# One empty visit and raw float32 products in the one-tile branch of a cross-attention and expert kernel

## The diff under test

On TensorE the one-tile branch becomes `steps_one`: `hidden_whole` and `outputs_whole` multiply the raw float32 weights by an unsplit copy of the slots (`xs_one`, one tile) and by the unsplit hidden tiles (`hid`, now four buffers). They wait for the weight transfers themselves and for gelu, no longer for the splits. ScalarE and VectorE still split all weights, slots and hidden tiles; ScalarE copies `xs_one` besides. Since raw weights are now read by TensorE, a chunk's buffer is loaded again only once its output products are done (`y_chunk`). The next expert's first hidden products and the turning of the outputs stand once, after the branches, where each branch had its own. Two stages are left: one empty visit with a one-tile load, after the last batch's routing, and the real stage. `results` follows each output copy by itself, the first token list is loaded ahead of chunks 4 and 5, and the loop of six warming products ahead of the first slots runs three times for four.

```diff
--- before.py
+++ after.py
@@ -192,15 +192,16 @@
         y_side = over(ctx, "y_side", [P, KC, CAP])
         gap(ctx, "gap_ctx", 2 * KC * S - 4 * NF * D - KC * CAP)
         xs_in = over(ctx, "xs_in", [TP, NST, D])
-        hid = over(ctx, "hid", [P, 2, CAP])
-        gap(ctx, "gap_v", NS * D - NST * D - 2 * CAP)
+        gap(ctx, "gap_v", NS * D - NST * D)
         hid_hl = over(ctx, "hid_hl", [P, 4, 2, CAP], F32R)
         xs_hl = over(ctx, "xs_hl", [P, 2, KC, CAP], F32R)
         res = over(ctx, "res", [TP, NST, D])
         res_b = over(ctx, "res_b", [TP, NST, D])
         b2_sb = over(ctx, "b2_sb", [TP, 1, D])
-        gap(ctx, "gap_k", 8 * S - (2 * NST + 1) * D)
+        xs_one = over(ctx, "xs_one", [P, KC, TP])
+        gap(ctx, "gap_k", 8 * S - (2 * NST + 1) * D - KC * TP)
         y_sb = over(ctx, "y_sb", [TP, NST, D])
+        hid = over(ctx, "hid", [P, 4, CAP])
 
 
         cst_in, router_in = sem("cst_in"), sem("router_in")
@@ -243,7 +244,7 @@
         w2_in = [sem(f"w2_in{i}") for i in range(4)]
         stored = sem("stored")
         b1_scaled = sem("b1_scaled")
-        xs_turned, xs_hi, xs_lo = sem("xs_turned"), sem("xs_hi"), sem("xs_lo")
+        xs_turned, xs_hi, xs_lo, xs_kept = sem("xs_turned"), sem("xs_hi"), sem("xs_lo"), sem("xs_kept")
         w1_hi, w1_lo, w2_hi, w2_lo = sem("w1_hi"), sem("w1_lo"), sem("w2_hi"), sem("w2_lo")
         h_out, gelu_done, h_hi, h_lo = sem("h_out"), sem("gelu_done"), sem("h_hi"), sem("h_lo")
         y_chunk, y_ready = sem("y_chunk"), sem("y_ready")
@@ -397,6 +398,7 @@
 
                     hold(sp, w1_lo, CH * e + c - 3)
                     hold(sp, w2_lo, CH * e + c - 3)
+                    hold(sp, y_chunk, CH * e + c - 3)
                 sp.dma_start(w1_raw[:, c % 4], w1[e, c]).then_inc(w1_in[c % 4], 16)
                 sp.dma_start(w2_raw[:, c % 4], w2[e, c]).then_inc(w2_in[c % 4], 16)
 
@@ -415,10 +417,10 @@
             sp.dma_start(b1_sb[:], b1).then_inc(b1_in, 16)
             hold(sp, scores_out, NI * B)
             load_bias(0)
+            hold(sp, numbered, 16 + 16 * NT * B)
+            load_tokens(0)
             load_chunk(0, 4)
             load_chunk(0, 5)
-            hold(sp, numbered, 16 + 16 * NT * B)
-            load_tokens(0)
 
             def expert(e, first=False, last=False):
 
@@ -672,17 +674,20 @@
 
                 if not (isinstance(e, int) and e == 0 and c < 2):
                     act.wait_ge(h_out, FT * e + NF * (c - 1))
+                    act.wait_ge(w1_lo, CH * e + c - 1)
                 nc.scalar.copy(w1_hl[:, c % 2, 0], w1_raw[:, c % 4]).then_inc(w1_hi, 1)
 
             def split_w2(e, c):
                 act.wait_ge(w2_in[c % 4], 16 * (2 * e + c // 4 + 1))
                 if not (isinstance(e, int) and e == 0 and c < 2):
                     act.wait_ge(y_chunk, CH * e + c - 1)
+                    act.wait_ge(w2_lo, CH * e + c - 1)
                 nc.scalar.copy(w2_hl[:, c % 2, 0], w2_raw[:, c % 4]).then_inc(w2_hi, 1)
 
             def split_slots(e):
                 for k in range(KC):
                     act.wait_ge(xs_turned, KC * e + k + 1)
+                    nc.scalar.copy(xs_one[:, k, :], ps_h[:, k, 0:TP]).then_inc(xs_kept, 1)
                     nc.scalar.copy(xs_hl[:, 0, k, :], ps_h[:, k, 0:CAP]).then_inc(xs_hi, 1)
 
             def keep_outputs(e):
@@ -695,9 +700,10 @@
 
             def gelu(e, f):
                 act.wait_ge(h_out, FT * e + f + 1)
-                if not (isinstance(e, int) and e == 0 and f < 2):
-                    act.wait_ge(h_lo, FT * e + f - 1)
-                nc.scalar.activation(hid[:, f % 2, :], ps_h[:, f % 4, 0:CAP], ACT.Gelu,
+                if not (isinstance(e, int) and e == 0 and f < 4):
+                    act.wait_ge(h_lo, FT * e + f - 3)
+                    act.wait_ge(y_chunk, CH * e + f // 2 - 1)
+                nc.scalar.activation(hid[:, f % 4, :], ps_h[:, f % 4, 0:CAP], ACT.Gelu,
                                      bias=b1s[:, e, f:f + 1],
                                      scale=STRETCH).then_inc(gelu_done, 1)
 
@@ -751,7 +757,7 @@
 
             v.memset(cum[:], 0.0).then_inc(counts_read, 1)
             v.memset(blank[:], int(NOWHERE)).then_inc(blank_set, 1)
-            for place, number in ((0, NST * TP), (E, 3 * TP), (E + 1, TP), (3 * E, 1), (3 * E + 1, 2), (3 * E + 2, E)):
+            for place, number in ((0, TP), (2 * E, 1), (2 * E + 1, E)):
                 v.memset(loads[0:1, place:place + 1], number).then_inc(loads_ready, 1)
 
             def split_lo(b, chunks=range(KC)):
@@ -1016,17 +1022,17 @@
                 if not (isinstance(e, int) and e == 0 and f < 4):
 
                     dve.wait_ge(y_chunk, CH * e + f // 2 - 1)
-                v.tensor_copy(hid_hl[:, f % 4, 0, :], hid[:, f % 2, :]).then_inc(h_hi, 1)
+                v.tensor_copy(hid_hl[:, f % 4, 0, :], hid[:, f % 4, :]).then_inc(h_hi, 1)
                 dve.wait_ge(h_hi, FT * e + f + 1)
-                less(hid_hl[:, f % 4, 1, :], hid[:, f % 2, :], hid_hl[:, f % 4, 0, :]).then_inc(h_lo, 1)
+                less(hid_hl[:, f % 4, 1, :], hid[:, f % 4, :], hid_hl[:, f % 4, 0, :]).then_inc(h_lo, 1)
 
             def results(e):
 
                 dve.wait_ge(y_chunk, CH * (e + 1))
-                dve.wait_ge(y_kept, KC * (e + 1))
                 dve.wait_ge(y_turned, e + 1)
                 dve.wait_ge(res_ready, e + 1)
                 for i in range(NST):
+                    dve.wait_ge(y_kept, KC * e + i + 1)
                     v.scalar_tensor_tensor(out=y_sb[:, i, :], in0=ps_y[0:TP, i, :], scalar=1.0 / STRETCH,
                                            in1=res_b[:, i, :], op0=ALU.mult, op1=ALU.add).then_inc(y_ready, 1)
 
@@ -1068,7 +1074,7 @@
             choose(B - 1, ps_a)
             place_tokens(B - 1, ps_c)
             dve.wait_ge(counts_read, B + 1)
-            v.tensor_copy(loads[0:1, 2 * E:3 * E], cum[0:1, :]).then_inc(loads_ready, 1)
+            v.tensor_copy(loads[0:1, E:2 * E], cum[0:1, :]).then_inc(loads_ready, 1)
             scale_tokens(B - 1)
             link.done()
             finish(B - 1)
@@ -1331,7 +1337,7 @@
 
             def first_inputs():
                 pe.wait_ge(tok_in, 16)
-                with pe.Fori(0, 4):
+                with pe.Fori(0, 3):
                     keep_warm(6)
                 turn_slots(0)
                 hidden(0, 0)
@@ -1345,6 +1351,39 @@
                     for i in range(NST):
                         last = nc.tensor.transpose(ps_h[:, k, i * TP:(i + 1) * TP], xs_in[:, i, k * P:(k + 1) * P], ident)
                     last.then_inc(xs_turned, 1)
+
+            def loaded(e, c, w_in):
+
+                pe.wait_ge(w_in[c % 4], 16 * (2 * e + c // 4 + 1))
+
+            def hidden_whole(e, c):
+
+
+                loaded(e, c, w1_in)
+                pe.wait_ge(xs_kept, KC * (e + 1))
+                for m in range(NF):
+                    f = NF * c + m
+                    if c < 2:
+                        pe.wait_ge(xs_lo, KC * (e + 1))
+                    else:
+                        pe.wait_ge(gelu_done, G0 + FT * e + f - 3)
+                    for k in range(KC):
+                        last = mm(ps_h[:, f % 4, 0:TP], w1_raw[:, c % 4, k, m * P:(m + 1) * P], xs_one[:, k, :],
+                                  start=(k == 0), stop=(k == KC - 1))
+                    last.then_inc(h_out, 1)
+
+            def outputs_whole(e, c):
+
+
+                loaded(e, c, w2_in)
+                for m in range(NF):
+                    f = NF * c + m
+                    pe.wait_ge(gelu_done, G0 + FT * e + f + 1)
+                    if f == 0:
+                        pe.wait_ge(y_ready, NST * e + 1)
+                    last = mm(ps_y[0:TP, 0, :], hid[:, f % 4, 0:TP], w2_raw[:, c % 4, m, :],
+                              start=(f == 0), stop=(f == FT - 1), skip_group_check=True)
+                last.then_inc(y_chunk, 1)
 
             def hidden(e, c, tiles=NST, later=None):
 
@@ -1389,13 +1428,14 @@
 
             def turn_outputs(e, tiles):
 
-                pe.wait_ge(y_kept, KC * (e + 1))
                 if tiles == 1:
-                    last = mm(ps_y[0:TP, 1, 0:E], low16[:], hot16[:, 0, :], start=True, stop=True, skip_group_check=True)
-                for i in range(tiles if tiles > 1 else 0):
-                    for k in range(KC):
-                        last = nc.tensor.transpose(ps_y[0:TP, i, k * P:(k + 1) * P], y_side[:, k, i * TP:(i + 1) * TP],
-                                                   cst[:, C_ID:C_ID + P])
+                    last = mm(ps_h[0:TP, 2, 0:E], low16[:], hot16[:, 0, :], start=True, stop=True, skip_group_check=True)
+                else:
+                    pe.wait_ge(y_kept, KC * (e + 1))
+                    for i in range(tiles):
+                        for k in range(KC):
+                            last = nc.tensor.transpose(ps_y[0:TP, i, k * P:(k + 1) * P], y_side[:, k, i * TP:(i + 1) * TP],
```

(47 more changed lines are left out.)

## The program it belongs to

```python
x = x + xattn(layernorm(x), ctx, ctx, Wq, Wk, Wv, Wo)   # 16 x 224 tokens, D = 512
...
logits = xf @ W_sw + b_sw
routes = argmax(softmax(logits))
xs = xf * factor[:, None]
buf[routes, pos] = xs                                   # 8 experts, capacity 448
h = gelu(einsum('ecd,edf->ecf', buf, W1) + b1)          # F = 2048
expert_out = einsum('ecf,efd->ecd', h, W2) + b2
final = where(keep, expert_out[routes, pos], xs)
x = x + final
```

## Baseline

| what | us |
|---|---|
| median of three runs | 1720.61 |
| the profiled execution, its time | 1726.59 |
| the profiled execution, its span | 1724.9 |
| TensorE busy (PE) | 1660.4 (96%) |
| VectorE busy (DVE) | 763.3 (44%) |
| ScalarE busy (ACT) | 769.7 (45%) |
| longest wait of PE after 1125 us: L1205, until "issue" | 17.7 |
| longest wait of PE L1363 for a weight split (DVE w_hl L748) | 3.5 |
| the first expert's second group of hidden products (one tile) starts at | 1189.13 |
| the last expert's output products end, its output copies (ACT L694) begin | 1711.79 |

### One profiled run, no edit

How to read it: one execution, slowest core, us unless ns; L and a number is a source line. 1 busy time by engine, 2 the same in 40 slices (tenths; PEclk the granted TensorE clock), 3 DMA queues, 4 the chain that set the end, 5 groups by cost and what they waited for, 6 DMA issues and landing times.

```text
span 1724.9 us, 33716 instructions
## 1 busy us (share of the span) xinstructions
PE 1660.4 (96%) x11921; PEld 1440.2 (83%) x11922; DVE 763.3 (44%) x1582; ACT 769.7 (45%) x1135; POOL 306.6 (18%) x310
## 2 busy tenths in 40 slices
PE   7999999999999999999999999957999999999986
PEld 7888888888888888888888888746899999999875
DVE  5224334244243342433424424153855556555686
ACT  3634535436345363453553634522634344343553
POOL 0001011011110110111101101024122140413243
PEclk9999999999999999999999999976999999999986
DMA  8546575474665745647547456452544343534360
GB/s 239 124 126 136 127 155 122 125 152 120 139 133 129 165 114 130 148 107 152 137 116 166 107 137 129 103 188 68 186 154 145 120 161 132 171 123 130 116 229 32
DMA packets 102277, 236.91 MB, mean 137 GB/s; under 512 B 28923, under 2 KB 31243, under 8 KB 102112
## 3 DMA queue, kind: packets, MB, share of 16 engines
q1 hardware_dynamic: 89408, 208.52, 45.3%
q0 software_dynamic: 12832, 27.88, 6.9%
HBM read 127.38 MB, written 22.05 MB: 87 GB/s over the span
## 4 chain that ended last, share of the span: by engine, by line
PE 91%; DVE 4%; issue 2%; DMA 1%; SPq 1%; ACT 1%; POOL 0%; DVEq 0%; ACTq 0%; POOLq 0%
PE ps_four L1123 16%; PE ps_four L1098 15%; PE ps_four L1363 14%; PE ps_scores L1386 12%; PE ps_scores L1158 11%; PE ps_four L1176 9%; PE ps_four L1141 5%; PE ps_four L1133 5%; DVE w_hl L748 2%; PE ps_four L1187 2%; PE ps_four L1147 1%; SPq L344 1%; DVE hid_hl L1019 1%; PE ps_four L1205 1%; PE ps_scores L1397 0%
## 5 line engine op out<-in xcount | busy, mean ns | idle before, releaser
L611 ACT ACTIVATE probs<-ps_scores 125x896 f32<-125x896 f32 x384 | 347.4, 919 | 145.6 <-PE ps_scores L1158 144.7
L1098 PE MATMUL ps_four<-ctx_hl,wk_hl 128*128 128x376 f32 x1488 | 300.3, 338 | 0.0
L1363 PE MATMUL ps_four<-xs_hl,w_hl 128*128 128x448 f32 (+2 forms) x1536 | 281.1, 342 | 10.8 <-DVE w_hl L748 7.3
L1363 PEld LDWEIGHTS ps_four<-xs_hl,w_hl 128*128 128x128 f32 x1536 | 259.4, 201 | 30.9 <-issue 14.6
L1123 PE MATMUL ps_four<-wv_hl,ctx_hl 128*125 128x512 f32 x1152 | 272.5, 395 | 0.0
L1123 PEld LDWEIGHTS ps_four<-wv_hl,ctx_hl 128*125 128x125 f32 x1152 | 213.5, 186 | 52.4
L1098 PEld LDWEIGHTS ps_four<-ctx_hl,wk_hl 128*128 128x128 f32 x1488 | 247.0, 189 | 6.8 <-issue 5.4
L1158 PEld LDWEIGHTS ps_scores<-q_st,k_st 96*125 96x125 f32 x1536 | 204.6, 189 | 48.4 <-issue 34.7
L1158 PE MATMUL ps_scores<-q_st,k_st 96*125 96x224 f32 x1536 | 235.8, 282 | 5.7 <-DMA k_st<-kq_hl 4.5
L748 DVE TENSOR_TENSOR kq_hl<-ps_four,kq_hl 128x375 fp32r<-128x375 f32 x128 | 69.5, 548 | 335.5 <-ACT kq_hl L589 335.5
L748 DVE TENSOR_TENSOR w_hl<-w_raw,w_hl 128x1024 fp32r<-128x1024 f32 x128 | 158.5, 1279 | 106.1 <-ACT w_hl L681 105.3
(11 more groups left out here) (141 smaller groups left out, 1502.7 us busy)
## 6 DMA issues: line engine op xcount, KB each, us to landing
k_st<-kq_hl SPq DMA_DIRECT2D x768, 93.8 KB, 2.1
w_raw<-w SPq DMA_DIRECT2D x128, 512.0 KB, 4.5
q_st<-kq_hl SPq DMA_DIRECT2D x192, 112.0 KB
ctx_raw<-ctx_t SPq DMA_DIRECT2D x32, 375.0 KB, 4.5
x_in<-x SPq DMA_DIRECT2D x16, 448.0 KB, 3.9
x_res<-x SPq DMA_DIRECT2D x16, 448.0 KB, 4.3
xrows<-rows POOLq DMA_DIRECT2D x16, 448.0 KB, 3.6
out<-xn POOLq DMA_DIRECT2D x16, 448.0 KB, 9.3
```

The costliest lines, as they stand in the source:

```text
L611: nc.scalar.activation(probs[0:SP, i % PB].rearrange("p (a h) l -> p a (h l)", a=2), ps_s[0:SP, i % 2, :, 0:2 * L], ACT.Sigmoid).then_inc( ...
L1098: last = mm(bank[:, 0:HALF + 1], w_hl["k"][:, a, k, g * P:(g + 1) * P], ctx_hl[:, c, k, h * (HALF - 1):h * (HALF - 1) + HALF + 1], start=( ...
L1363: last = mm(ps_h[:, f % 4, 0:n_slots], w1_hl[:, c % 2, a, k, m * P:(m + 1) * P], xs_hl[:, d, k, 0:n_slots], start=(k == 0 and n == 0), sto ...
```

## Measured

The kernel now needs 0.8% less time.

The change makes the kernel a little faster: 1711.78 us (median of 20 runs, 1708.99 to 1713.97) against 1724.98 us before (20 runs, 1712.20 to 1737.60). The ratio is 0.992, with a 95% interval of 0.9898 to 0.9941. The spread shrinks too: 25.4 us between the fastest and the slowest run before, 5.0 us after.

What follows compares the result with a forecast made beforehand. VectorE was taken to bound the one-tile visits, except where TensorE's lower clock made TensorE the bound. Gains of 4, 1 in each of two visits, 1.5 and 1.5 us, less 2 and 1, netted 6 us: 1714 us, range 1698 to 1733.

Steps and rivals of the forecast that it cites:

- the start of the sum: Whole kernel: time before the change, 1720.61 us, from which the predicted 6 us gain was taken.
- TensorE no longer waiting for weight splits: One-tile visits: most of the gain was to come from this, since VectorE still needs nearly 5 us a chunk.
- the way to a slower end: All three one-tile visits: TensorE idles behind VectorE, drops its clock, takes 7.5 us a chunk; kernel ends near 1745 us.
- the estimate of 3.7 us against 4.2 us: TensorE's full-clock chunk, one-tile visits: hidden products fall to 1.8 us, outputs rise to 1.9 us; 3.7 after 4.2.
- The last visit, sized at 1 us and 1.5 us at the end: Last visit: 1 us gained, as gelu still waits for splits; 1.5 us more from results following each output copy.
- The middle one-tile visit: Last visit but one: 1 us gained, since gelu still waits for the split four tiles back.
- The first visit, sized at 4 us: First one-tile visit: about 4 us gained, where TensorE had waited 3.5 us for one weight split.
- 1 us for the branches of four and three tiles: Larger branches, now entered without an earlier empty visit: a loss of 1 us.
- VectorE at nearly 5 us a chunk: One-tile visits: VectorE still splits every weight chunk and hidden tile, needs nearly 5 us a chunk, and bounds them.
- The warming products: Ahead of the first slots: six fewer of 24 warming products, which took 7.85 us, save 1.5 us.
- The extra copies of the slots: Unsplit slot copies added for the raw products: a loss of about 2 us.
- the removed empty visits: Before the first real visit: they lay in the shadow of a 17.7 us wait, so no gain was counted.

## Looking back

### Why the prediction was right in its direction and wrong in most of its steps

The forecast was 1714 us with 6 us gained; 1711.78 us was measured, inside the range, and 13.2 us below the median of the kernel before, which 20 runs put at 1724.98 us and not at 1720.61. The direction held, with double the gain; most of the terms did not. That the time came out within 2.3 us of the forecast is luck: the start of the sum was 4.4 us too low, and what turned out to be the largest term, TensorE's time at its lower clock, was not in it.

**The main cause.** The raw float32 products in the one-tile branch make the gain, because TensorE spends less time at its lower level of 1.2 GHz in these visits. With the split products put back, and everything else of the change kept, the kernel took 1724.1 us, a ratio of 0.9991 (0.9962 to 1.002) to the kernel before. With raw products that also wait for all the splits it took 1713.54 us. These two have the same VectorE work, waits for the same three splits, and the same straight-line code; the form of the product moves 10.6 us, and the ten times of the one kernel (1716.29 to 1733.04) do not overlap with the ten of the other (1710.40 to 1716.14). The prediction had put most of the gain on TensorE no longer waiting for weight splits. That step was wrong: with all those waits back, the kernel was still 10.1 us faster than the kernel before, which took 1723.64 us in the same series. In the trace before, the granted clock was 0.53 from 1189 to 1207 us and 0.51 from 1673 to 1697 us, and a chunk took 7.65 us; after, TensorE's chunks run at 1.00 until it has to wait, and take 3.49 us. The spread fits: of the kernel before, one execution took 1735.37 us with a mean granted clock of 0.967 and another 1715.57 us with 0.981, and its fastest of 20, 1712.20 us, is about as fast as the changed kernel. Between the two kernels this mean tells nothing, for the changed one shows 0.976 to 0.981. That the gain goes through the clock is read from these records; no run held the clock up under split products, so that was not tried by itself.

**The clock was taken as the risk, and it was the gain.** The prediction saw a granted clock of 0.72 and 0.56 in two stretches of 20 us before the change, added up its gains at full clock, and named the lower level as the way to a slower end: raw products would idle behind VectorE and fall to 1.2 GHz in all three visits. They do idle, and they do fall after some gaps, but they come back: raw products with the old waits put back ran at full speed again about 5 us after a gap of 2.09 us, while split products, busy without a break, stayed at 0.50 from 1700 to 1718 us. Split products can come back as soon: once they did within 6 us.

At full clock neither form would pace the visit: split chunks followed each other in 4.05 us (1191.97 to 1196.02, in the kernel with split products put back), raw ones in 3.49, VectorE in about 4.2. So the estimate of 3.7 us against 4.2 us for TensorE's work was near, and beside the point: what mattered was the time at half clock. Its source was weak, though. It read four passes against three out of two attention rows, records of 358 ns for raw and 282 ns for split products, but these are lengths of records that overlap, and two of 358 are less than three of 282. In the one-tile visits a chunk's output products took 1.72 us raw (1669.38 to 1671.10), where 1.9 was said, and 1.43 us split. The Trainium skill's page "TensorE: Matmul & The Clock Gate" (section "What's actually happening") says the throttled clock is the default and activity releases it; the traces agree in that it fell behind the gaps of 2.42 us (before) and 2.09 us (raw products with the old waits), and in that the raw products got it back. They differ in the split products of 1700 to 1718 us, which by the profile were busy throughout and stayed at 0.50; there the measurement decides.

**The last visit, sized at 1 us and 1.5 us at the end.** It gained 12.0 us up to its last output product (44.8 to 32.8 us) and lost 1.7 us behind it. Results that follow each output copy by itself were to save 1.5 us at the end; but in VectorE's program the results stand behind splits that nobody reads any more, and it was not done with them. The chain after, in order of time, ends like this:

```profile
1680.97 2.35 DVE w_hl L754 x2
1683.33 4.62 DVE hid_hl L1025
1687.97 0.64 DVE hid_hl L754
1688.68 0.64 ACT hid L706
1689.37 3.36 PE ps_scores L1384 x4
...
1693.67 1.22 DVE w_hl L754
...
1697.42 1.80 DVE y_sb L1036 x3
```

The output copies began at 1692.75 us and the results only at 1696.74: 4.0 us, against 2.3 before (1711.79 to 1714.10).

**The middle one-tile visit** (the last but one) was sized at 1 us gained and lost 0.7 us: the next expert's first hidden products end 7.1 us earlier than before (1659.9 against 1667.0), where the visit itself began 7.8 us earlier (at 1613.09 against 1620.92, behind the expert ahead). There the slots of the next expert were late: TensorE waited 6.84 us for that gather, then ran at half speed.

```profile
1639.98 1.88 PE L1384 MATMUL ps_scores<-w_raw,hid 128*112 128x512 f32 x4
1648.70 3.25 PE L1352 MATMUL ps_four<-cst,xs_in 112*128 112x112 f32 x16 [6.84 <-DMA xs_in<-xrows,tok_next]
```

**The first visit, sized at 4 us.** It gained 6.9 us (44.1 to 37.2), of which 2.2 are given back at once: TensorE had stood idle for 7.49 us behind VectorE, and the next expert's first hidden products took 7.32 us for 5.12.

```profile
1219.73 7.32 PE L1402 MATMUL ps_four<-xs_hl,w_hl 128*128 128x448 f32 x24 [7.49 <-DVE xs_hl L754]
```

The 3.5 us gap before had been read as a wait for a weight split, as the profile names it:

```profile
1189.13 5.37 PE L1363 MATMUL ps_four<-xs_hl,w_hl 128*128 128x112 f32 x24 [3.52 <-DVE w_hl L748]
```

It was most likely code: by the order of the program that group needs only splits that were made before the last batch was routed, and the DMA queues from 1180 to 1195 us show three loads of instructions (queue, kind: packets, MB, share), two between 1184 and 1185 us and one between 1188 and 1190, around the gap,

```profile
q8 instruction: 3, 0.05, 1.8%
```

where after the change the only one is on another queue:

```profile
q14 instruction: 1, 0.01, 0.1%
```

The Trainium skill's page "Runtime: NRT & Kernel Launch" (section "Instruction fetch mechanics") says that a taken branch to code outside the loaded pages makes the engine wait for a fetch; the loads beside the gap agree. The gap is gone in every kernel with the one-tile branch written out straight, also in the one with split products, which gained nothing. The prediction also took off 1 us for the branches of four and three tiles, which no empty visit passes any more. That loss does not show: in the changed kernel TensorE was busy without a break from 1220 to 1613 us, through the visits that use them.

**VectorE at nearly 5 us a chunk** was too much: from one pair of weight splits to the next it took 4.2 us (1668.25 to 1672.44).

```profile
1668.25 2.35 DVE L754 TENSOR_TENSOR w_hl<-w_raw,w_hl 128x1024 fp32r<-128x1024 f32 x2
...
1672.44 2.35 DVE L754 TENSOR_TENSOR w_hl<-w_raw,w_hl 128x1024 fp32r<-128x1024 f32 x2
```

That it bounds the visits held for the first and the last visit of the changed kernel. With the hidden splits of the first and last visit cut from 448 to 112 columns the kernel took 1696.11 us, 15.7 us less than the median of the changed kernel.

**The warming products** took 2.2 us less (7.85 to 5.63; 1.5 was said), but the first hidden products behind them ran partly at the lower level, 6.67 us for 5.11, so about 0.7 us is left in this execution. It need not be so: behind the same 18 products they took 5.08 us in the kernel with raw products and the old waits, and 5.09 us in the one with shorter splits. The extra copies of the slots, put at 2 us, cost 0.4 us at the start (from the first transposition to the first product 3.51 and 3.91 us). That the removed empty visits would bring nothing held: TensorE stood idle for 16.83 us ahead of the warming products where it had been 17.74.

The parts add up, but for rounding, to the 17.4 us between the two profiled spans: 3.0 us ahead of the first visit, 6.9 gained in it, 2.2 lost behind it, 0.7 lost in the middle one-tile visit, 12.0 gained in the last and 1.7 lost at the end. The first of these is not a steady gain: in the profiles of all five kernels the warming products start anywhere between 1166.06 and 1172.04 us.

### What to carry to other kernels

Read the granted clock of the very stage that a change acts on, and cost both forms at the clock each is granted there, not at the full one; a kernel whose time wanders from run to run with its mean granted clock is a hint that such a stage exists. A branch that no longer needs an operand brings only part of its gain as long as another engine still prepares that operand: here the dead splits paced the visits, delayed the last results, and were worth more (15.7 us for cutting part of them in two visits) than the change itself.

### What the runs showed of the hardware that had not been expected

- Split products of 112 and 512 columns, behind 128-column and 112-column weight loads, stayed at the lower clock for 18 us of unbroken busy time (0.50 from 1700 to 1718 us); raw float32 products of the same shapes were back at full speed about 5 us after a gap of 2.09 us. Split products came back within 6 us in another visit, so the long stay is not certain in each case, and why it comes is open.
- In the last visit of the changed kernel a VectorE instruction that takes 0.39 us elsewhere took 4.69 us while GpSimd added two tensors of 112x2048 elements; in the first visit another, of 0.63 us, took 5.55:

```profile
1683.24 4.69 DVE L1025 CAST hid_hl<-hid 128x448 fp32r<-128x448 f32 x1
```

```profile
1683.09 4.59 POOL L551 TENSOR_TENSOR res_b<-res,b_sb 112x2048 f32<-112x2048 f32 x1 [1.18 <-DMA res<-out,tok]
```

The Trainium skill's "GPSIMD Engine Reference" (section "Specifications") says that the two engines share SBUF interfaces and contend on some VectorE instructions; the two rows agree, and the stall was about as long as the addition. Each visit has such an addition. In the last visit the VectorE instruction that it holds up stands on the chain that ended last, after the change as before it (5.59 us from 1691.79).
